# Layer 0 attention of a two-layer gated cross-attention kernel: context loads on two queues, another place for the row of shifts, another fixed order on every engine

## The diff under test

The context loads of the groups 2 and 3 move from ScalarE's queue to SyncE's, behind the loads of `x` and ahead of `b_qv` and `W_qv`; groups 0 and 1 stay on ScalarE's. On GpSimd, `shift_row` (it waits for `b_qv`, `W_qv` and the two small loads beside them) goes behind the inverse roots of the groups 0, 1 and 2. The fixed lists of ScalarE, VectorE and TensorE for this part hold the same stages in another order. No instruction is added or taken away.

```diff
--- before.py
+++ after.py
@@ -375,6 +375,9 @@
             def load(to, fro, sig):
                 sp.dma_start(to, fro).then_inc(sig.sem, 16)
 
+            c_in = ctx_1024.rearrange("b s d -> s b d")
+            for w in flows[2:4]:
+                load(c_all[:, w.group, :], c_in[:, w.group, :], ld_c[1])
             load(bqv, b_qv.partition_broadcast(P), ld_sim)
             load(wqv, W_qv.rearrange("(c p) o -> p c o", p=P), ld_sim)
             load(gw1, gate_w1, ld_l0)
@@ -470,7 +473,7 @@
                 pool.wait_ge(a["a_hqT"].sem, g + 1)
                 nc.gpsimd.tensor_tensor(w.feat3, w.hcT, w.hqT, ALU.mult).then_inc(a["a_f3"].sem, 1)
 
-            shift_row(), root_in(0), root_in(1), root_in(2), root_in(3), shifted(0), shifted(1), shifted(2)
+            root_in(0), root_in(1), root_in(2), shift_row(), root_in(3), shifted(0), shifted(1), shifted(2)
             shifted(3), row_weights(0), row_weights(1), row_weights(2), row_weights(3), product_feature(0)
             product_feature(1), product_feature(2), product_feature(3), root_out(0), root_out(1), root_out(2)
             root_out(3)
@@ -554,8 +557,8 @@
                 .then_inc(ld_sim.sem, 16)
             load(bsim[:, :], b_sim.partition_broadcast(P), ld_sim)
             c_in = ctx_1024.rearrange("b s d -> s b d")
-            for i, w in enumerate(flows):
-                load(c_all[:, w.group, :], c_in[:, w.group, :], ld_c[i // 2])
+            for w in flows[0:2]:
+                load(c_all[:, w.group, :], c_in[:, w.group, :], ld_c[0])
             act.wait_ge(ld_const.sem, 32)
             nc.scalar.activation(gates[:, :], gates_raw[:, :], ACT.Tanh).then_inc(gates_up.sem, 1)
 
@@ -629,14 +632,14 @@
                     nc.scalar.activation(w.relu[:, q, :], w.bank[1][:, q * S:(q + 1) * S], ACT.Relu, bias=gb1[:, 0:1],
                                          accum_out=hsum[:, GB * g + q:GB * g + q + 1])
 
-            squared_in(0), squared_in(1), squared_in(2), squared_in(3), context_turned(0), turned_in(0)
-            context_turned(1), turned_in(1), context_turned(2), turned_in(2), context_turned(3), turned_in(3)
-            exp_rows(0), exp_rows(1), exp_rows(2), exp_rows(3), weights_turned(0), exp_batch(0), exp_batch(1)
-            weights_turned(1), weights_turned(2), weights_turned(3), attended(0), attended(1), attended(2)
-            exp_batch(2), exp_batch(3), attended(3), squared_out(0), turned_out(0), squared_out(1)
-            gate_weights_turned(), squared_out(2), up_weights_turned(), squared_out(3), gate_hidden(0)
-            turned_out(1), turned_out(2), down_weights_turned(), gate_hidden(1), turned_out(3), gate_hidden(2)
-            gate_hidden(3)
+            squared_in(0), squared_in(1), squared_in(2), squared_in(3), turned_in(0), context_turned(0)
+            context_turned(1), context_turned(2), turned_in(1), context_turned(3), turned_in(2), exp_rows(0)
+            turned_in(3), exp_rows(1), exp_rows(2), exp_batch(0), exp_rows(3), weights_turned(0)
+            weights_turned(1), weights_turned(2), exp_batch(1), attended(0), attended(1), attended(2)
+            weights_turned(3), exp_batch(2), exp_batch(3), attended(3), squared_out(0), squared_out(1)
+            squared_out(2), turned_out(0), turned_out(1), gate_weights_turned(), squared_out(3)
+            up_weights_turned(), gate_hidden(0), turned_out(2), gate_hidden(1), down_weights_turned()
+            turned_out(3), gate_hidden(2), gate_hidden(3)
             meet(act)
             for n in range(1, MIX, 2):
                 act.wait_ge(m["m_mm"].sem, n + 1)
@@ -969,16 +972,16 @@
                 w = flows[g]
                 nc.vector.tensor_scalar(w.mean, w.total, -1.0 / D, None, ALU.mult).then_inc(a["a_mean"].sem, 1)
 
-            total(0), mean_in(0), total(1), mean_in(1), variance_in(0), total(2), mean_in(2), total(3)
-            variance_in(1), mean_in(3), norm_in(0), variance_in(2), norm_in(1), variance_in(3), norm_in(2)
-            weigh(0), weigh(1), norm_in(3), weigh(2), row_max(0), row_max(1), weigh(3), row_max(2)
-            spread_max(0), inverse_sums(0), row_max(3), spread_max(1), inverse_sums(1), spread_max(2)
-            spread_max(3), batch_max(0), inverse_sums(2), inverse_sums(3), batch_max(1), batch_max(2)
-            mean_product(0), batch_max(3), mean_product(1), mean_token(0), mean_weights(0), mean_token(1)
-            mean_weights(1), mean_product(2), mean_token(2), residual(0), mean_out(0), mean_weights(2)
-            mean_product(3), variance_out(0), mean_token(3), mean_weights(3), norm_out(0), residual(1)
-            residual(2), mean_out(1), mean_out(2), residual(3), variance_out(1), mean_out(3), variance_out(2)
-            norm_out(1), norm_out(2), variance_out(3), norm_out(3)
+            total(0), mean_in(0), total(1), mean_in(1), total(2), variance_in(0), mean_in(2), total(3)
+            variance_in(1), mean_in(3), norm_in(0), variance_in(2), norm_in(1), variance_in(3), weigh(0)
+            norm_in(2), norm_in(3), weigh(1), row_max(0), spread_max(0), weigh(2), row_max(1), inverse_sums(0)
+            spread_max(1), row_max(2), weigh(3), spread_max(2), batch_max(0), inverse_sums(1), inverse_sums(2)
+            row_max(3), spread_max(3), mean_product(0), batch_max(1), mean_token(0), inverse_sums(3)
+            mean_weights(0), batch_max(2), mean_product(1), batch_max(3), mean_token(1), mean_weights(1)
+            mean_product(2), mean_token(2), residual(0), mean_weights(2), residual(1), mean_out(0), mean_out(1)
+            mean_product(3), mean_token(3), variance_out(0), mean_weights(3), variance_out(1), residual(2)
+            norm_out(0), mean_out(2), norm_out(1), residual(3), variance_out(2), mean_out(3), norm_out(2)
+            variance_out(3), norm_out(3)
             meet(dve)
 
 
@@ -1508,13 +1511,13 @@
                     ins = tr(bank[0][:, c * P:(c + 1) * P], w2n[:, c * P:(c + 1) * P], ident[:, :])
                 ins.then_inc(prep_ps.sem, 1)
 
-            turn_context(0), turn_context(1), turn_context(2), turn_context(3), turn_in(0), turn_in(1)
-            row_part(0), turn_in(2), similar(0), similar(1), turn_in(3), similar(2), row_part(1), similar(3)
-            row_part(2), row_part(3), turn_weights(0), spread_max(0), spread_max(1), spread_max(2)
-            spread_max(3), attend(0), turn_weights(1), turn_weights(2), turn_weights(3), attend(1), attend(2)
-            attend(3), project(0), project(1), project(2), project(3), turn_out(0), turn_gate_weights()
-            turn_up_weights(), gate_hidden(0), turn_out(1), turn_out(2), turn_down_weights(), gate_hidden(1)
-            gate_hidden(2), turn_out(3), gate_hidden(3)
+            turn_context(0), turn_context(1), turn_in(0), turn_context(2), turn_in(1), row_part(0), similar(0)
+            turn_context(3), turn_in(2), turn_in(3), similar(1), row_part(1), similar(2), row_part(2)
+            spread_max(0), row_part(3), similar(3), turn_weights(0), spread_max(1), spread_max(2)
+            turn_weights(1), spread_max(3), turn_weights(2), attend(0), attend(1), attend(2), turn_weights(3)
+            project(0), project(1), attend(3), project(2), project(3), turn_out(0), turn_out(1)
+            turn_gate_weights(), turn_up_weights(), gate_hidden(0), gate_hidden(1), turn_out(2)
+            turn_down_weights(), gate_hidden(2), turn_out(3), gate_hidden(3)
             meet(pe)
```

## The program it belongs to

```python
# x: 16 x 128 x 128, ctx_1024: 16 x 128 x 128, all float32
def _L0_xattn_ref(encoder_hc, decoder_hq, w_sim, b_sim, W_qv, b_qv):   # hc = layernorm(x), hq = ctx_1024
    w1, w2, w3 = (w_sim[:d], w_sim[d:2 * d], w_sim[2 * d:])
    Sim = (encoder_hc @ w1)[:, :, None] + (decoder_hq @ w2)[:, None, :] + jnp.einsum('bid,bjd->bij', encoder_hc * w3, decoder_hq) + b_sim[0]
    A = jax.nn.softmax(Sim, axis=2)
    hq_hat = jnp.einsum('bij,bjd->bid', A, decoder_hq)
    Batt = jax.nn.softmax(jnp.max(Sim, axis=2), axis=1)
    hc_bar = jnp.einsum('bi,bid->bd', Batt, encoder_hc)[:, None, :]
    hc_hat = jnp.broadcast_to(hc_bar, encoder_hc.shape)
    feats = jnp.concatenate([encoder_hc, hq_hat, encoder_hc * hq_hat, encoder_hc * hc_hat], axis=-1)
    return feats @ W_qv + b_qv

def _L0_ffn_ref(x, gate_w1, gate_b1, gate_w2, gate_b2, ...):
    h = jax.nn.relu(jnp.einsum('bsh,oh->bso', x, gate_w1) + gate_b1)
    g = (jnp.einsum('bso,eo->bse', h, gate_w2) + gate_b2).mean(axis=1)
    ...   # g mixes the weights of eight experts, then a two-layer feed-forward part with them

x = x + tanh(g_xattn[0]) * _L0_xattn_ref(_layernorm(x), ctx_1024, ...)
x = x + tanh(g_ffn[0]) * _L0_ffn_ref(_layernorm(x), ...)
x = x + tanh(g_xattn[1]) * _L1_xattn_ref(_layernorm(x), ctx_1024, ...)   # 16 heads
x = x + tanh(g_ffn[1]) * _L1_ffn_ref(_layernorm(x), ...)                 # routed attention
```

## Baseline

| what | value |
|---|---|
| time, median of 3 | 703.5 us (702.5 to 704.51) |
| profiled execution: its own time, its span | 704.32 us, 702.6 us |
| granted TensorE clock over the span | 0.970 |
| busy share of the span: TensorE, VectorE, ScalarE, GpSimd | 92%, 85%, 77%, 30% |
| layer 0 attention up to the barrier | about 0 to 68.5 us of the span |
| busy in 0 to 104 us: PE, DVE, ACT, POOL | 78.85, 74.87, 55.17, 49.68 us |

### One profiled run, no edit

The page is one execution under the profiler, slowest core; times in us unless marked ns, Lnnn a source line. Parts: engine busy times, 40 slices in busy tenths (PEclk is TensorE's granted clock), DMA queues, the critical chain, the costliest instruction groups (busy, mean ns, idle before and its releaser), DMA issues.

```text
span 702.6 us, 17822 instructions
## 1 busy us (share of the span) xinstructions
PE 642.9 (92%) x6175; PEld 500.0 (71%) x6175; DVE 598.7 (85%) x1809; ACT 541.9 (77%) x1914; POOL 209.9 (30%) x230
## 2 busy tenths in 40 slices
PE   2986999996888999999999999999999999999977
PEld 2883887865565777777767777787767777787746
DVE  3993798977589999999999999999999999989683
ACT  4837255554758989898898889898898889898845
POOL 3531677500211413132221403132221403131211
PEclk9998999998889999999999999999999999999999
DMA  6900025000000000000000000000000000000000
GB/s 174 363 4 0 1 67 174 1 1 2 0 2 1 1 6 0 5 0 4 0 4 4 0 4 0 4 0 4 0 4 4 0 4 0 4 0 4 6 1 8
DMA packets 13588, 15.10 MB, mean 21 GB/s; under 512 B 2130, under 2 KB 10731, under 8 KB 13300
## 3 DMA queue, kind: packets, MB, share of 16 engines
q1 hardware_dynamic: 10612, 13.63, 5.7%
q10 hardware_dynamic: 2944, 1.05, 0.6%
HBM read 13.64 MB, written 1.05 MB: 21 GB/s over the span
## 4 chain that ended last, share of the span: by engine, by line
PE 77%; DVE 9%; issue 5%; ACT 5%; DMA 1%; POOL 1%; ACTq 1%; POOLq 0%; DVEq 0%
PE bank L1807 8%; PE bank L1775 7%; PE bank L1764 6%; PE bank L1638 5%; PE bank L1640 5%; PE bank L1639 5%; PE bank L1691 5%; PE bank L1793 5%; PE bank L1705 4%; PE bank L1698 4%; PE bank L1712 4%; PE bank L1674 2%; PE bank L1540 2%; PE bank L1725 2%; PE bank L1684 2%
## 5 line engine op out<-in xcount | busy, mean ns | idle before, releaser
L508 POOL TENSOR_TENSOR merge_region<-merge_region,late_region 128x512 f32<-128x512 f32 x64 | 71.8, 1121 | 106.6 <-DVE late_region L1221 106.6
L706 ACT ACTIVATE merge_region<-bank,late_region 128x128 f32<-128x128 f32 x256 | 90.1, 391 | 0.1
L523 POOL TENSOR_TENSOR early_region<-early_region,late_region 128x512 f32<-128x512 f32 x32 | 34.4, 1078 | 148.9 <-DVE late_region L1330 148.9
L755 ACT ACTIVATE early_region<-bank,late_region 128x64 f32<-128x64 f32 x256 | 76.7, 336 | 0.1
L437 POOL TENSOR_TENSOR late_region<-late_region,minus_half 128x1 f32<-128x1 f32 (+1 forms) x40 | 26.5, 664 | 133.6 <-DVE late_region L1154 117.9
L1807 PEld LDWEIGHTS bank<-expert_region,early_region 128*128 128x128 f32 x512 | 62.9, 192 | 4.7 <-ACT early_region L773 0.9
L1807 PE MATMUL bank<-expert_region,early_region 128*128 128x128 f32 x512 | 64.0, 275 | 0.4 <-ACT early_region L773 0.4
L1775 PE MATMUL bank<-expert_region,w1n 128*128 128x512 f32 x128 | 63.8, 603 | 0.0
L706 ACT ACTIVATION_READ_ACCUMULATOR merge_region<-bank,late_region 128x1 f32 x256 | 59.1, 231 | 0.0
L755 ACT ACTIVATION_READ_ACCUMULATOR early_region<-bank,late_region 128x1 f32 x256 | 58.6, 229 | 0.0
L1698 PEld LDWEIGHTS bank<-ident,merge_region 128*128 128x128 f32 x256 | 32.9, 146 | 31.0 <-issue 24.2
(11 more groups left out here) (322 smaller groups left out, 1932.4 us busy)
## 6 DMA issues: line engine op xcount, KB each, us to landing
expert_region<-in_L_ffn_TW SPq DMA_DIRECT2D x2, 2048.0 KB, 10.3
x_all<-in_x SPq DMA_DIRECT2D x4, 256.0 KB, 6.3
early_region<-in_ctx ACTq DMA_DIRECT2D x4, 256.0 KB, 7.9
expert_region<-in_L_ffn_w_out SPq DMA_DIRECT2D x1, 1024.0 KB, 13.4
out_x<-w1n SPq DMA_DIRECT2D x16, 64.0 KB, 1.5
wq<-in_L_xattn_Wq SPq DMA_DIRECT2D x1, 512.0 KB
wk<-in_L_xattn_Wk SPq DMA_DIRECT2D x1, 512.0 KB
value_region<-in_L_xattn_Wv SPq DMA_DIRECT2D x1, 512.0 KB
```

The costliest lines, as they stand in the source:

```text
L508: nc.gpsimd.tensor_tensor(part, part, rinv[:, 4 * j:4 * j + 4].unsqueeze(2).to_broadcast([P, 4, S]), ALU.mult).then_inc(t["x_pn"].sem, 1)
L706: ins = nc.scalar.activation(Pm[:, 4 * j + h, :], bank[S_BANK[j]][:, h * S:(h + 1) * S], ACT.Exp, bias=nmx[:, 4 * j + h:4 * j + h + 1], ac ...
L755: ins = nc.scalar.activation(P2[:, g, at], bank[T_BANK[g]][:, at], ACT.Exp, bias=nm2[:, g, h:h + 1], accum_out=den[:, g, h:h + 1])
```

## Measured

The kernel now needs 0.55% less time.

| | before | after |
|---|---|---|
| time, median of 20 executions each | 704.5 us (702.5 to 707.76) | 700.95 us (698.39 to 704.39) |
| ratio after / before, 95% interval | | 0.9945 [0.9932, 0.9958], 3.9 us |
| profiled execution: time, span, granted clock | 704.32, 702.6 us, 0.970 | 702.73, 701.0 us, 0.973 |

The change is faster by 0.55%; the 3.9 us are the ratio times 704.5 us (the two medians differ by 3.55 us).

The account below looks back on a forecast made before the run. VectorE was taken to bound most of the part before the barrier, with its dense stretch's start and the tail setting the time. 2.7 + 1.5 + 0.5 = 4.7 us saved gave 698.8 us, likely bounds 696 and 701.5 us.

Parts of the forecast that it names:

- The earlier start: Before the barrier: VectorE's first norm near 12.2 us, TensorE's first turned norm near 14.5 us; 2.7 us saved.
- The squares out of the tail: Before the barrier: ScalarE squares groups 1 and 2 in its waiting gap, taking about 1.5 us out of the tail.
- The order in between: Between start and tail, before the barrier: the order there was forecast to save 0.5 us.
- Passed on one to one: From the barrier at about 68.5 us on: what is saved before it reaches the end in full.
- The way to the other side: W_qv lands later, holding the last root and VectorE's list some 2 us beyond all savings: 705.5 us; chance of slower 0.06.

## Review

### Why the prediction was right in size, with one term of the wrong sign

The forecast was 698.8 us, 4.7 us less than the 703.5 us of three executions, from an earlier start (2.7 us), ScalarE's squares taken out of the tail (1.5 us), and order in between (0.5 us), all of it passed on to the end. Measured were 700.95 us and 3.9 us less. Start and tail came out near their size, the order in between did not; that the total lies so near the forecast is in part luck, as the 0.8 us between the barrier and the end are not accounted for.

**The main cause.** The gain is 3.9 us (ratio 0.9945 [0.9932, 0.9958]). Most of it is the start: two context loads on SyncE's queue and three inverse roots ahead of the row of shifts, with every other list untouched, gave a ratio of 0.9966 [0.9948, 0.9984], 2.4 us, and brought the first product that VectorE reads behind the barrier from 68.71 to 66.33 us, at the same granted clock in the tail (0.76). It works only as a pair. With only the two loads moved the ratio was 0.9992 [0.9974, 1.001]: the first root still stood behind W_qv (row of shifts at 14.42 us, first norm at 15.86 us). With only the three roots moved it was 1.001 [0.9987, 1.0033]: VectorE's first norm was early at 13.11 us, but TensorE stood before context that came at 16.30 us. The rest is the new tail list, worth some 1.4 us, less what the new order ahead of it costs; these two are read from profiles below.

**The earlier start, 2.7 us: right in size, by another way.** The prediction put VectorE's first norm near 12.2 us and TensorE's first turned norm near 14.5 us; they came at 11.16 and 14.37 us. The third part of `x` was summed at 8.17 us without a wait; it was the fourth, at 10.29 us, that held the norm. The first weighing of a turned group moved by 2.73 us, the end of the part by 2.38 us from the start alone. The prediction tied the gain to TensorE turning a normed group ahead of the last contexts. That wasn't needed: with TensorE's old list the first group was weighed only 1.25 us earlier (17.64 against 18.89 us), and the end still moved by 2.38 us. The other 1.1 us came from GpSimd, which the prediction doesn't price: its additions to `x` had started earlier too and were over at 19.47 us when VectorE normed group 3, which took 1.11 us in place of 2.06.

**The context queue.** With all four context loads on ScalarE's queue and TensorE's old list, TensorE got the second half at 15.34 us before, and at 16.75 and 16.30 us with only the tail or only the roots changed. With two on SyncE's queue and TensorE's old list it turned all 16 blocks without a pause, from 12.40 or 12.65 us. W_qv, now behind them, let the row of shifts run at 14.47 us in place of 13.45; but in two other kernels with the old queues it did so at 14.09 and 15.19 us, so a price of the moved loads on W_qv isn't shown. The Trainium skill, "DMA: Bandwidth & Descriptors", section "Queues, rings and completion order", says that each DMA engine takes turns between the queue rows that have work, a packet at a time. The traces agree in that the loads moved behind `x` in the other queue came earlier; that it is by packets no run here shows.

**The squares out of the tail, 1.5 us: about right.** The squares did move: ScalarE was busy for 4.94 us between 40 and 53 us against 1.75, and for 11.04 us between 53 and 68.5 us against 13.76. From the end of the last residual to the first product behind the barrier the part shrank from 14.24 to 11.75 us, both with TensorE's clock lowered there (0.76 and 0.85). At the full clock it took 12.95 us in two kernels with the old tail, and 10.29 and 10.47 us in two with the new one. So the tail is 2.5 us shorter either way, and VectorE gives back about 1.1 us of that, because one output norm more now stands ahead of the last residual: some 1.4 us are left, near the forecast. By the times the tail is worth between 1.1 us (ratio 0.9945 with the whole change, 0.996 with only the tails of the three lists as before) and 2.6 us (0.9963 with nothing but the new tails, 12 of whose 13 executions had a mean clock of 0.978 or more).

**The order in between, 0.5 us: this is the term that failed, and its sign is the other way.** With the new start, the old tail and the new order between them the last residual ended at 53.12 us, against 52.07 us with the new start and both old lists: 1.05 us later. Of this 0.29 us are a later first norm, 0.29 us more busy time of VectorE up to there (36.71 against 36.42 us) and 0.47 us more idle time. The clock isn't the reason: up to the last residual it was 1.00 with the new order and 0.96 without. One thing that the new order costs is seen in the trace: it puts the norms of the groups 2 and 3 partly beside GpSimd's additions, and these eight blocks took 4.07 us, where four take 1.11 us without them. By the times the new order gave 0.4 us on top of the start (ratios 0.996 and 0.9966, with overlapping intervals) and cost 1.5 us without it (703.28 us for all new lists with the old start, 701.75 us for only their tails), so its worth in the median stays open.

The 3.05 us at the barrier are then 2.40 us of start, less 1.05 us for the order in between, less 0.79 us by which the last residual ends later with the new tail, plus 2.49 us of shorter tail. Each figure is from single profiled executions, but at a like clock the lengths of the tail repeat from kernel to kernel within 0.2 us.

**Passed on one to one: not in one execution.** In the two profiles 3.05 us at the barrier became 2.03 us at the start of the mixing and 1.6 us over the span. TensorE's granted clock was 0.57 between 65 and 73 us, right behind the barrier; before it had been low (0.54) at 60 to 64 us, ahead of the barrier, and for a shorter time at 70 to 74 us. Over the executions it comes out the other way: at a mean clock of 0.978 or more the median fell from 703.16 to 698.87 us (4.3 us), below it from 705.24 to 702.68 us (2.6 us), and 9 of 20 executions were in the first class after, 11 of 33 before. The step from 3.05 us at the barrier to 3.9 us is open: it may go with the clock, or with the inputs, since they came earliest in the profiled execution of before: TensorE had its first context at 12.43 us there, and at 12.93, 12.99 and 13.80 us in the three other kernels with all context loads on ScalarE's queue. No experiment held either of them fixed.

**The way to the other side** was that a later W_qv would hold the last root and VectorE's list. The row of shifts ran 1.02 us later (14.47 us) and the fourth root at 14.83 us, but VectorE needed that root only after 17 us. With only the loads moved, where all four roots stand behind W_qv, that wait did appear: VectorE was idle for 4.55 us.

What stays open is the worth of the new lists in the median: 1.5 us by the ratio with all new lists and the old start (0.9978 [0.9962, 0.9994]), and more, 2.6 us, with only their tails new (0.9963 [0.9949, 0.9976]), though the first kernel has all that the second has.

### What to carry to other kernels

Where the first work of a full engine stands behind two inputs, look for both before taking one away: here each half of the remedy measured nothing (0.9992 and 1.001), and the pair 0.34%. When two engines are slowed by working side by side, as VectorE's norms (2.06 against 1.11 us) beside GpSimd's additions, the order of a list also decides what runs beside what; the earlier start gained 1.1 us by it. Before two profiles are compared at a marker, compare the clock and the arrival of the inputs up to it: the same tail list took 12.95 or 14.2 us, and a tail worth some 1.4 us looked like 0.4 us.

### What the runs showed of the hardware

One kernel's executions fall into groups by their mean granted TensorE clock: the kernel after took 698.82 us in the median of six executions at 0.983 and 702.7 us in that of eight at 0.973. A difference of 3.9 us between two single executions of this program is thus no evidence on its own. A marker at the end of the part (the first product behind the barrier) moves too: by 1.3 us with TensorE's clock in the 14 us ahead of it (12.95 us at 1.00, 14.24 us at 0.76), and with the inputs, as the second half of the context came at 15.34, 16.30 and 16.75 us in three kernels that load it alike.

VectorE's weighing of a group (128x512, one instruction) took 1.20 us when it began at 16.16 us beside a running GpSimd addition of the shifts to `x`, and 0.53 us when it began at 21.27 us, ahead of the next addition (21.50 us). Four norm instructions of 128x128 took 1.11 us without and 2.06 us with such an addition beside them. The Trainium skill, "SBUF — State Buffer", section "SBUF: two separate sides", says that VectorE in its two-port modes and GpSimd hold one pair of ports in turn, for a whole instruction. The trace agrees in that the weighing that began beside a running addition took 0.67 us longer than its like; that ports are the reason, and that they are held for a whole instruction, no run here shows.
